# Edge sums of a graph attention layer: node-major one-hot matrices from numbers broadcast through DRAM

**Profile.** One profiled execution on the slowest core, in us unless ns is written; L12 is line 12 of the kernel. 1 busy time (PEld: TensorE's weight loads), 2 busy tenths in 40 slices (PEclk: granted clock), 3 DMA queues, 4 the chain that ended last, 5 costly groups with the idle time before them and its releaser, 6 DMA issues. The chain is left out here.

```text
span 5898.5 us, 99645 instructions
## 1 busy us (share of the span) xinstructions
PE 3159.0 (54%) x32292; PEld 2644.0 (45%) x32293; DVE 4302.2 (73%) x7830; ACT 2180.2 (37%) x3842; POOL 1905.4 (32%) x1622
## 2 busy tenths in 40 slices
PE   4633599456520333335777777777743673359500
PEld 3532355333310333335776666776631562258500
DVE  7678799889844677776888888888778647743366
ACT  4654343222200000004666666666644441124200
POOL 3022000000044730004565555555520007720276
PEclk8865699778765555556666676556657885579855
DMA  4000111000012889882111111111217101168622
GB/s 122 0 22 28 64 56 54 18 25 29 18 55 57 267 297 311 301 303 68 40 41 41 40 40 41 40 40 40 39 18 259 54 26 49 51 185 268 178 75 72
DMA packets 353707, 550.30 MB, mean 93 GB/s; under 512 B 53884, under 2 KB 256942, under 8 KB 328382
## 3 DMA queue, kind: packets, MB, share of 16 engines
q1 hardware_dynamic: 167758, 364.19, 18.5%
q0 software_dynamic: 62192, 110.85, 7.7%
q10 hardware_dynamic: 123648, 73.94, 4.1%
HBM read 396.41 MB, written 149.10 MB: 92 GB/s over the span
## 5 line engine op out<-in xcount | busy, mean ns | idle before, releaser
L1204 POOL DMA_INDIRECT su_got<-unit_rows,su_src x768 | 971.4, 1265 | 1240.8 <-ACTq L1265 563.8
L1219 PE MATMUL su_ps_t<-ident_b,su_hot 128*128 128x128 bf16 x6144 | 692.0, 295 | 441.0 <-DVE su_hot L1314 306.0
L1219 PEld LDWEIGHTS su_ps_t<-ident_b,su_hot 128*128 128x128 bf16 x6144 | 590.9, 161 | 515.7 <-issue 316.7
L1271 ACT ACTIVATE su_turned<-su_ps_t 128x1024 bf16<-128x1024 bf16 x768 | 740.6, 1015 | 59.8 <-PE su_ps_t L1219 59.8
L1081 PE MATMUL ro_ps<-parts,ro_hot 128*128 x5120 | 284.5, 235 | 461.3 <-DVE ro_hot L1108 461.3
L1314 DVE TENSOR_TENSOR su_hot<-su_places,su_local 128x2048 bf16<-128x2048 bf16 x384 | 470.3, 1225 | 36.7
L1081 PEld LDWEIGHTS ro_ps<-parts,ro_hot 128*128 128x128 bf16 x5120 | 260.8, 128 | 485.3 <-issue 485.3
L821 POOL DMA_INDIRECT fi_probe<-sorted_keys,fi_chunk_idx x129 | 122.2, 947 | 1074.1 <-DVEq L906 1033.3
L1238 PE MATMUL su_ps_s<-su_parts,su_hot 128*128 128x60 bf16 x6144 | 415.6, 242 | 7.1 <-DVEq L1362 7.1
L1114 DVE TENSOR_REDUCE ro_rows<-ro_ps 128x640 f32<-128x1920 f32 x160 | 344.3, 2152 | 101.2 <-DMA unit_rows<-ro_rows 101.1
L1238 PEld LDWEIGHTS su_ps_s<-su_parts,su_hot 128*128 128x128 bf16 x6144 | 410.5, 166 | 7.3 <-DVEq L1362 7.3
(11 more groups left out here) (422 smaller groups left out, 7152.9 us busy)
## 6 DMA issues: line engine op xcount, KB each, us to landing
ro_lows<-src_low SPq DMA_DIRECT2D x160, 1024.0 KB
unit_rows<-ro_rows ACTq DMA_DIRECT2D x160, 336.0 KB
ce_w<-in_fpack SPq DMA_DIRECT2D x144, 321.0 KB, 4.2
outputs_of_four<-so_result SPq DMA_DIRECT2D x128, 256.0 KB, 2.4
we_rows<-outputs_of_four SPq DMA_DIRECT2D x32, 1024.0 KB, 4.9
ce_x<-expert_rows SPq DMA_DIRECT2D x144, 128.0 KB, 3.5
expert_results<-ce_out ACTq DMA_DIRECT2D x144, 128.0 KB, 3.8
su_got<-unit_rows,su_src POOLq DMA_INDIRECT x768
```

Source lines behind the costliest of these rows:

```text
L1204: pool.indirect_dma_start(got[u][:, t, :, :].rearrange("e k c -> e (k c)"), None, D["rows"], bass.IndirectOffsetOnAxis(ap=src[u][:, t:t + ...
L1219: ins = pe.transpose(ps_t[t % 2][:, r, :], hot[u][:, :, t * RUN + r], K.ident_b[:, :])
L1271: act.activation(turned[:, t * RUN:(t + 1) * RUN, :], ps_t[t % 2][:, :, :], ACT.Copy).then_inc(t_used, 1)
```

**Old kernel.**

| | before |
|---|---|
| median of 3 runs | 5887.24 us |
| profiled execution, its own time | 5900.28 us |
| span of that execution | 5898.5 us |
| TensorE matmul busy | 3159.0 us (54%) |
| VectorE busy | 4302.2 us (73%) |
| ScalarE busy | 2180.2 us (37%) |
| GpSimd busy | 1905.4 us (32%) |
| mean granted TensorE clock | 0.667 |

**Reference program.**

```python
h = (x_flat @ W_gat).reshape(M, HEADS, NUM_EXPERTS)      # M = 16384, 4 heads, 4 experts
a_src = (h * att_src).sum(-1)
a_dst = (h * att_dst).sum(-1)
e = jax.nn.leaky_relu(a_src[src] + a_dst[dst], negative_slope=0.2)
e_max = jax.ops.segment_max(e, dst, num_segments=M)
ee = jnp.exp(e - e_max[dst])
denom = jax.ops.segment_sum(ee, dst, num_segments=M)
alpha = ee / (denom[dst] + 1e-16)
msg = h[src] * alpha[:, :, None]
agg = jax.ops.segment_sum(msg, dst, num_segments=M).reshape(M, HEADS * NUM_EXPERTS) + b_gat
```

**Patch.** The local numbers of a turn (32 for each partition, bf16) are stored to a small DRAM buffer, and all 4096 of them are loaded back to each of the 128 partitions. VectorE compares them there with the partition's own number, which gives the one-hot matrices with nodes on the partitions (`nodes`). TensorE uses `nodes` for the scores at once, then transposes it; ScalarE's copies out of PSUM now are `hot`, the stationary operand of the sums, with contiguous columns. The row gathers go six turns deep, local numbers are made five turns ahead and last in VectorE's turn, comparisons three turns ahead; the messages are double buffered, and the messages of the next turn come first in VectorE's turn. ScalarE copies the gather's indices first in a turn, and three of the next turn-but-one's four transposed tiles last. The list `places` falls away.

```diff
--- before.py
+++ after.py
@@ -1130,7 +1130,9 @@
 def sums_stage(nc, K, D):
 
 
+
     T = 4
+    DEEP = 6
     TURNS = TQ * P // T
     N = T * RUN
     held = []
@@ -1143,28 +1145,31 @@
         sb = lambda n, s, d=F32: ctx.enter_context(nc.sbuf_tensor("su_" + n, s, d))
         pb = lambda n, s, d=F32: ctx.enter_context(nc.psum_tensor("su_" + n, s, d))
         three = lambda n, s, d=F32: [sb(f"{n}{k}", s, d) for k in range(3)]
-        base, src = sb("base", [P, 1]), three("src", [P, T], I32)
+        base, src = sb("base", [P, 1]), [sb(f"src{k}", [P, T], I32) for k in range(DEEP)]
         early = ExitStack()
         eb = lambda n, s: early.enter_context(nc.sbuf_tensor("su_" + n, s, F32))
         steps, one, unit, under = eb("steps", [P, TQ * P]), eb("one", [P, TQ * P]), eb("unit", [P, TQ * P]), eb("under", [P, P])
         early.close()
-        got, hot, turned = three("got", [P, T, RUN, UROW]), three("hot", [P, P, N], BF16), sb("turned", [P, N, P], BF16)
-        places = sb("places", [P, P, N], BF16)
-        local, adst, both = sb("local", [P, N], BF16), sb("adst", [P, N, HEADS]), sb("both", [P, 2, N, HEADS])
+        got = [sb(f"got{k}", [P, T, RUN, UROW]) for k in range(DEEP)]
+        lows = [sb(f"lows{k}", [P, P * N], BF16) for k in range(2)]
+        nodes, hot = [sb(f"nodes{k}", [P, P, N], BF16) for k in range(2)], three("hot", [P, N, P], BF16)
+        local = [sb(f"local{k}", [P, N], BF16) for k in range(2)]
+        adst, both = sb("adst", [P, N, HEADS]), sb("both", [P, 2, N, HEADS])
         sc, bound = both[:, 0], both[:, 1]
-        msg, parts = sb("msg", [P, N, ROW]), three("parts", [P, N, 3 * ROW], BF16)
+        msg, parts = [sb(f"msg{k}", [P, N, ROW]) for k in range(2)], three("parts", [P, N, 3 * ROW], BF16)
         tile_sums = K.X[:, :, :].rearrange("p b f -> p (b f)")[:, 0:ROW * TQ * P].rearrange("p (c t) -> p c t", c=ROW)
         keep = sb("keep", [P, TQ * P])
         ps_t = [pb(f"ps_t{k}", [P, RUN, P], BF16) for k in range(2)]
         ps_d = [pb(f"ps_d{k}", [P, 512]) for k in range(3)]
         ps_s = [pb(f"ps_s{k}", [P, 2 * T, 64]) for k in range(3)]
...
-        gathered = [sem(f"gathered{k}") for k in range(3)]
...
+        gathered, lows_in = [sem(f"gathered{k}") for k in range(DEEP)], [sem(f"lows_in{k}") for k in range(2)]
         block = ctx.enter_context(nc.Block())
         last = TURNS - 1
         alive = lambda it: not isinstance(it, int) or 0 <= it <= last
@@ -1182,23 +1187,34 @@
 
         def turns(body, engine):
 
-            for it in range(3):
+            for it in range(DEEP):
                 body(it, it, 0)
-            with engine.Fori(0, TURNS // 3 - 2) as i:
-                for u in range(3):
-                    body(3 * i + 3 + u, u, i + 1)
-            for u in range(3):
-                body(TURNS - 3 + u, u, TURNS // 3 - 1)
+            with engine.Fori(0, TURNS // DEEP - 2) as i:
+                for u in range(DEEP):
+                    body(DEEP * (i + 1) + u, u, i + 1)
+            for u in range(DEEP):
+                body(TURNS - DEEP + u, u, TURNS // DEEP - 1)
 
         @block.sync
         def _(sp):
+            def turn(it):
+                slot = D["locals"][it % 3]
+
+                sp.wait_ge(local_ready, it + 1)
+                sp.dma_start(slot.rearrange("(e n) -> e n", n=N), local[it % 2][:, :]).then_inc(local_kept, 16)
+                at_least(sp, nodes_ready, 2 * (it - 1))
+                sp.wait_ge(local_kept, 16 * (it + 1))
+                sp.dma_start(lows[it % 2][:, :], slot.partition_broadcast(P)).then_inc(lows_in[it % 2], 16)
+
             sp.dma_start(steps[:, :], D["unit_steps"].rearrange("(p t) c -> p (t c)", p=P)).then_inc(loaded, 16)
+            for it in range(TURNS):
+                turn(it)
 
         @block.gpsimd
         def _(pool):
             def turn(it, u, k):
                 pool.wait_ge(src_ready, it + 1)
-                at_least(pool, msg_ready, it - 2)
+                at_least(pool, msg_ready, it - DEEP + 1)
                 pool.sem_inc(begun, 1)
                 for t in range(T):
                     pool.indirect_dma_start(got[u][:, t, :, :].rearrange("e k c -> e (k c)"), None, D["rows"],
@@ -1209,42 +1225,39 @@
 
         @block.tensor
         def _(pe):
-            def turn_hot(it, u):
-                for t in range(T):
-                    n = T * it + t
-                    if t % 2 == 0:
-                        pe.wait_ge(hot_ready, 2 * it + t // 2 + 1)
-                    at_least(pe, t_used, n - 1)
-                    for r in range(RUN):
-                        ins = pe.transpose(ps_t[t % 2][:, r, :], hot[u][:, :, t * RUN + r], K.ident_b[:, :])
-                    ins.then_inc(t_done, 1)
-
             def scores(it, u):
                 dst = blocks_of(nc, mybir.EngineType.PE, K.dst_blocks, it * T, T)
+                pe.wait_ge(nodes_ready, 2 * (it + 1))
                 at_least(pe, d_used, it - 2)
                 for t in range(T):
-                    pe.wait_ge(t_used, T * it + t + 1)
                     for r in range(RUN):
-                        ins = pe.matmul(d_view(u)[:, t * RUN + r, :], turned[:, t * RUN + r, :],
+                        ins = pe.matmul(d_view(u % 3)[:, t * RUN + r, :], nodes[u % 2][:, :, t * RUN + r],
                                         K.dst_parts[:, bass.ds(dst[t], 1), :].rearrange("p a c -> p (a c)"), start=True,
                                         stop=True)
                 ins.then_inc(d_done, 1)
 
+            def turn_nodes(it, u):
+                for t in range(T):
+                    at_least(pe, t_used, T * it + t - 1)
+                    for r in range(RUN):
+                        ins = pe.transpose(ps_t[t % 2][:, r, :], nodes[u % 2][:, :, t * RUN + r], K.ident_b[:, :])
+                    ins.then_inc(t_done, 1)
+
             def sums(it, u):
+                pe.wait_ge(t_used, T * (it + 1))
                 pe.wait_ge(parts_ready, it + 1)
                 at_least(pe, s_used, it - 2)
                 for t in range(T):
                     for r in range(RUN):
-                        ins = pe.matmul(ps_s[u][:, t, 0:3 * ROW], hot[u][:, :, t * RUN + r],
-                                        parts[u][:, t * RUN + r, :], start=r == 0, stop=r == RUN - 1)
+                        ins = pe.matmul(ps_s[u % 3][:, t, 0:3 * ROW], hot[u % 3][:, t * RUN + r, :],
+                                        parts[u % 3][:, t * RUN + r, :], start=r == 0, stop=r == RUN - 1)
                 ins.then_inc(s_done, 1)
 
             def turn(it, u, k):
                 if alive(it + 2):
-                    turn_hot(it + 2, (u + 2) % 3)
+                    scores(it + 2, u + 2)
+                    turn_nodes(it + 2, u + 2)
                 sums(it, u)
-                if alive(it + 2):
-                    scores(it + 2, (u + 2) % 3)
 
             pe.wait_ge(row_ready, 1)
             pe.matmul(ps_s[2][:, 0, 0:1], under[:, :], base[:, :], start=True, stop=True).then_inc(base_done, 1)
@@ -1254,8 +1267,8 @@
             ins.then_inc(idx_done, 1)
             pe.wait_ge(idx_ready, 1)
             for it in range(2):
-                turn_hot(it, it)
                 scores(it, it)
+                turn_nodes(it, it)
             turns(turn, pe)
 
         @block.scalar
@@ -1264,42 +1277,46 @@
                 act.activation(src[u][:, :], K.unit_idx[:, bass.ds(it * T, T)], ACT.Copy)
                 act.drain().then_inc(src_ready, 1)
 
-            def turn_copy(it):
-                at_least(act, d_done, it)
-                for t in range(T):
+            def turn_copy(it, u, tiles):
+                at_least(act, s_done, it - 2)
+                for t in tiles:
                     act.wait_ge(t_done, T * it + t + 1)
-                    act.activation(turned[:, t * RUN:(t + 1) * RUN, :], ps_t[t % 2][:, :, :],
+                    act.activation(hot[u % 3][:, t * RUN:(t + 1) * RUN, :], ps_t[t % 2][:, :, :],
                                    ACT.Copy).then_inc(t_used, 1)
 
-            def weigh(it):
+            def weigh(it, u):
                 act.wait_ge(diff_ready, it + 1)
-                act.activation(msg[:, :, 0:HEADS], sc, ACT.Exp).then_inc(w_ready, 1)
+                at_least(act, parts_ready, it - 1)
+                act.activation(msg[u % 2][:, :, 0:HEADS], sc, ACT.Exp).then_inc(w_ready, 1)
 
             def turn(it, u, k):
-                if alive(it + 3):
+                m, p = msg[u % 2], parts[u % 3]
+                if alive(it + DEEP):
                     act.wait_ge(gathered[u], 16 * T * (k + 1))
-                    sources(it + 3, u)
+                    sources(it + DEEP, u)
+                if alive(it + 1):
+                    weigh(it + 1, u + 1)
                 act.wait_ge(msg_ready, it + 1)
                 at_least(act, s_done, it - 2)
-                act.activation(parts[u][:, :, 0:ROW], msg[:, :, :], ACT.Copy).then_inc(high_ready, 1)
```

(108 more changed lines are left out.)

**Effect.** New time over old: 0.9629, so faster.

The kernel after the change takes 5669.41 us (median of 4 runs, 5661.73 to 5672.87) against 5886.6 us for the kernel before in the same comparison. The ratio is 0.9629, with a 95% interval of 0.9614 to 0.9645: 217 us less.

What follows compares the result with a forecast made beforehand. It took the longest of VectorE, TensorE and the DRAM loop as bound, about 7.6 us a turn: 192 x 1.0 us is 195 us off, less some 5 us for pipeline filling, 5697 us. Forecast 5695 us, range 5550 to 5860.

Steps and rivals of the forecast that it cites:

- the main lever: Edge sums, VectorE: two comparisons of 1.225 us a turn replaced by two halves of a form costing 1.287 us whole.
- a turn of 7.6 us: Edge sums: the new turn, about 7.6 us where it was 8.62 us, over 192 turns.
- 6.6 us with its gaps: Edge sums, VectorE: about 5.8 us busy a turn after the change, near 6.6 us with its gaps.
- VectorE sets the pace, and the rest is short waits and drains: Edge sums before the change: VectorE busy 802 us in 1000, 6.9 us a turn, the rest short waits and drains.
- The comparison falls by 1.16 us a turn: Edge sums: VectorE falls by 1.16 us a turn, priced from the row building's 1.287 us for 128x4096 elements.
- TensorE comes near it, 7.4 us, and the tiles' copies hold it up: Edge sums: transposes 3.6, sums 1.7, scores 2.1, so 7.4 us a turn; the last two tiles of transposes wait for copies.
- The next store queues behind the broadcast, a loop of 6.5 to 7.5 us: Edge sums, DRAM trip: the store queues behind the 1 MB load and lands before the next broadcast, 6.5 to 7.5 us.
- The longest of these, about 7.6 us: Edge sums: the new turn is the longest of the VectorE, ScalarE, GpSimd, TensorE and DRAM loop terms, about 7.6 us.
- ScalarE's 5.9 us: Edge sums: ScalarE keeps its four copies of 1.015 us, about 5.9 us a turn in all.
- filling the longer pipeline: Start of the edge sums: some 5 us lost once, taken off the 195 us gain.

**Why the prediction held, and which of its steps did not.**

Forecast were 5695 us with a range of 5550 to 5860; 5669 us were measured. The direction and the main lever, a cheaper comparison on VectorE, were right. That the sum came within 26 us was luck: it was built on a turn of 7.6 us set by TensorE or the trip through DRAM, and neither sets it. VectorE does, for which 6.6 us with its gaps were forecast and 7.31 us measured; with 6.6 us the same sum gives 5887 - 192 x 2.02 + 5, about 5504 us, below the range.

**The main cause.** VectorE sets the pace of the edge sums before and after, and the change does two things for it. It makes the comparison cheaper, 2 x 0.756 us a turn where it was 2 x 1.225 us, and it takes waits out of VectorE's chain. The cheap form alone, in the old order and layout (where it leaves out the dependence on the edges), took 5777 us (ratio 0.9823, 106 us less). The new order, buffers and layout alone, with the comparison at its old price, took 5739 us (ratio 0.9762, 144 us less than the kernel before in the same comparison). Both together are the change, 0.9629 and 217 us, less than the sum of the two. Added to the other, the cheap form is worth 0.0133, some 78 us, and the new order 0.0194, some 114 us: the order is the larger part either way.

**The waits.** VectorE had three: 0.48 us a turn for ScalarE's exp, which stood behind four copies of 1.015 us, 0.39 us for gathered rows, and 0.16 us for TensorE's sums of the turn before, which still read the buffer of the next one-hot matrices. With the new order and the comparison at its old price about 0.05 us of them was left, and the turn took 7.72 us where it was 8.56 us. On the old order with the cheap form, the waits were removed one by one, with nothing else of the change. With ScalarE's exp moved ahead of its fourth copy the ratio went from 0.9823 to 0.9729; with six gather buffers too, to 0.9705; and with six buffers for the one-hot matrices as well, so that a comparison no longer waits for the sums of the turn before, to 0.9516 (5598 us). The last was the largest, 146.7 us of waiting in 1250 us, and the prediction did not name it. In the kernel after it is down to 2.2 us, which the comparison waits for transposes: it writes buffers that only scores and transposes read. That the waits are the mechanism is shown by these runs; how the time that the change saves splits among the three was not measured in its own order. In that order the cheap form brings one of them back: the wait for gathered rows is 0.35 us a turn in the kernel after.

**"VectorE sets the pace, and the rest is short waits and drains."** Half right. Of a turn of 8.56 us, 6.92 us were busy, but 1.05 us were the three waits. With the cheap comparison alone the first grew to 0.90 us a turn, and of 0.94 us saved about 0.6 us reached the turn. The idle time ahead of the bounding engine should have been a term of the sum.

**"The comparison falls by 1.16 us a turn."** Mis-sized: 0.94 us. The row building's comparison treats 4096 elements in one instruction, 1287 ns; two instructions of 2048 take 2 x 756 = 1512 ns. If a price is a fixed part and a part for each element, these two give a fixed part of 225 ns for each instruction (an estimate from the two sizes), and a price taken from an instruction of another size must be split so. The Trainium skill ("VectorE: DVE Perf Modes", "Side-by-side: where the cycles go for N=2048 bf16") gives 1224 ns for two and 693 ns for four elements a cycle, and in "The perf-mode tier table" it has the tensor_tensor at best at the former. The trace agrees with the first (1225 ns) and has 756 ns in place of the second.

**"TensorE comes near it, 7.4 us, and the tiles' copies hold it up."** The prices were near: scores with strided weights 2.1 us a turn, as estimated, sums 1.4 us instead of 1.7, and TensorE busy 6.55 us in all. That it comes near to setting the turn was wrong. Contiguous weights in the scores took 1.1 us a turn off TensorE and left the time at 5664 us; a third PSUM buffer for the transposes took ScalarE's waits for them away and left it at 5661 us. The granted clock rose from 0.63 before the change to 0.75 after it, and TensorE's matmul busy share from 74% to 90%; with the contiguous weights in the scores the clock was 0.76 at 75% busy. As TensorE does not set the turn, no run ties any of the gain to the clock.

**"The next store queues behind the broadcast, a loop of 6.5 to 7.5 us."** Wrong. In the three turns shown the load is issued 1.5 to 2.0 us after the store, and the queue then idles 4.5 us and more; over 1250 us it waited 838.9 us for VectorE's new local numbers and 269.3 us for stores to land. What the broadcast costs is traffic: with 64 KB instead of 1 MB a turn the ratio was 0.9545 instead of 0.9629, some 50 us, and VectorE's wait for gathered rows was 6.2 us instead of 59.3 us in 1250 us. The gathers land later beside the load, and six buffers do not hide it: each gather still starts only when the messages six turns before are made, and its local numbers are wanted five turns ahead. From those messages to the local numbers the median is 10.6 us, one and a half turns, where it was 9.1 us before the change.

**"The longest of these, about 7.6 us."** None of the terms named is that long: TensorE has 7.4 us, the loop through DRAM at most 7.5 us, and ScalarE's 5.9 us is 5.5 us by the rows it is read from (641.43 us in 1000) and 5.7 us in the kernel after. The turn is VectorE's 5.88 us busy plus 1.43 us idle, of which the waits for rows and broadcast are 0.48 us (59.3 and 22.1 us over 171 turns) and for most of the rest the profile names no other engine or transfer. The turns account for 1.25 us x 191 = 238 us less, and the first sums come 10 us later, where 5 us were forecast for filling the longer pipeline.

**What to carry to other kernels.**

Make the bounding engine's instruction cheaper and look for the next wait in its chain in the same breath: here 0.94 us saved gave 0.6 us, and three waits taken away after it gave 0.9 us more (0.9823 to 0.9516). A buffer that a late consumer still reads is such a wait, and it may show in full only when the others are gone (0.16 us a turn at first, 0.90 us at last). A busy share of 90% proves no bound: halving a part of such an engine's work, or giving it a buffer more, is a quick test.

**What the runs showed of the hardware that was not expected.**

Small matmuls with stationary columns 64 bytes apart cost twice those with contiguous ones: 32 scores took 2.1 us strided and 1.0 us contiguous in otherwise the same kernel, at granted clocks of 0.75 and 0.76. The mean weight load is 166 ns in the first and 100 ns in the second.

The gathers that GpSimd issues are dearer beside VectorE's two-operand bf16 comparison. Their mean was 1271 ns in the kernel before and 1286 ns in the new order with that form, and 1085 ns after the change, with the broadcast's traffic cut (1086 ns) or not. In the kernel before, the gathers that ran beside a comparison took 1465 ns and the others 956 ns; after the change it was 1138 and 1039 ns. The form is not all of it: with the cheap form in the old order the mean was 1159 ns, and 1099 ns once the exp was moved. The profile's times on GpSimd are rough, so only the differences are read. The Trainium skill ("SBUF — State Buffer", "Who interferes with whom") says that VectorE shares a port pair with GpSimd, both for instructions with two SBUF inputs and for its faster one-source modes, and infers that a tensor_tensor does not hold up the generation of descriptors. The trace differs from that inference, and the measurement decides: the two-operand form, 2.45 us a turn, costs the gathers more than the one-operand form, 1.51 us a turn; which port does it, no run here tells.
